# The last two output slots of one node group and the first two hidden slots of the next share their places in the schedule

## What was changed

With `OVERLAP = 2`, slots 0 and 1 keep their ticks (26 and 27 of a unit) and slots 2 to 47 come two slot places later, that is about three ticks. Slots 46 and 47 of a group so fall on the same ticks as slots 0 and 1 of the next: at each tick the older group's slot is issued first, which gives the order 45, 46, 0', 47, 1', and then three ticks without a slot before 2'. The wait of slot 0 for all the adds of the group before is replaced by one for each bank, and slot 47 (bank 7) waits until ScalarE has read slot 0' out of bank 7. The copy of the expert weights (`prob`) moves from tick 27 to tick 30 on VectorE. After the last unit the order is 45, 0', 1', 46, 47.

```diff
--- before.py
+++ after.py
@@ -1652,7 +1652,7 @@
         "pe": {"transpose": 15, "logits": 19, "shares": 27, "share_T": 31},
         "act": {"deviation": 8, "transpose": 16, "split": 20, "softmax": 23},
         "dve": {"bias": 0, "last_add": 2, "attention": 4, "stats": 6, "norm": 11, "softmax": 21, "split": 22,
-                "shares": 25, "prob": 27, "share_T": 29, "biased": 33}}
+                "shares": 25, "prob": 30, "share_T": 29, "biased": 33}}
     LATE = {"sync": 1, "pe": 0, "act": 0, "dve": 1}
     FIRST_SLOT = 26
     OWN_LOAD = 17
@@ -1758,9 +1758,11 @@
                  "prob": SLOTS - 1}
 
 
+        OVERLAP = 2
+
         def slot_tick(k):
 
-            return FIRST_SLOT + CHUNKS * k // SLOTS
+            return FIRST_SLOT + CHUNKS * (k if k < OVERLAP else k + OVERLAP) // SLOTS
 
 
 
@@ -1815,14 +1817,19 @@
                 if ordered and c < LAST_CHUNKS:
                     edge(UNITS, c, True)
                 for tick, _, what, back in plan:
-                    if tick == c and not (back == 1 and isinstance(what, int)) and not isinstance(what, tuple):
+                    if tick == c and not (back == 1 and isinstance(what, int) and what >= OVERLAP) \
+                            and not isinstance(what, tuple):
                         planned(UNITS, what, back, 1 if back == 0 else GT)
-            for group, tiles in ((UNITS - 1, GT), (UNITS, 1)):
-                for k in range(slots_of_group(tiles)):
-                    part(group, tiles, k)
-                    for p in AHEAD:
-                        if group < UNITS and AHEAD[p] == k:
-                            part(group + 1, 1, p)
+            for k in range(OVERLAP, SLOTS):
+                if k == SLOTS - OVERLAP:
+                    for first in range(OVERLAP):
+                        part(UNITS, 1, first)
+                part(UNITS - 1, GT, k)
+                for p in AHEAD:
+                    if AHEAD[p] == k:
+                        part(UNITS, 1, p)
+            for k in range(OVERLAP, slots_of_group(1)):
+                part(UNITS, 1, k)
 
         @block.sync
         def _(sp):
@@ -2215,18 +2222,24 @@
                     if k == 0:
                         pe.wait_ge(s_wlo, NW)
                         pe.wait_ge(s_xlo, grp * KC + KC)
-                        pe.wait_ge(s_ya, 1 + grp * GT * X)
                     if not isinstance(k, int):
                         return
                     kind, m, e, c, bank = list(products_of(tiles))[k]
                     done_before = 1 + grp * GT * X
+                    follows = not (isinstance(grp, int) and grp == 0)
                     if kind == "hidden":
                         if m == 1 and c == 0:
                             pe.wait_ge(s_hlo, grp * CH + rank[(0, e, KC - 1)] + 1)
                         if bank == 6 and e >= 1:
                             pe.wait_ge(s_ya, done_before + (e - 1) * tiles + min(2, tiles))
+                        if bank == 6 and e == 0 and follows:
+                            pe.wait_ge(s_ya, done_before - GT + 2)
                         if bank == 7 and e >= 2:
                             pe.wait_ge(s_ya, done_before + (e - 1) * tiles)
+                        if bank == 7 and e < 2 and follows:
+                            pe.wait_ge(s_ya, done_before - GT if e == 0 else done_before)
+                        if m == 0 and c == 1 and e == 0 and follows:
+                            pe.wait_ge(s_hhi, (grp - 1) * CH + rank[(1, X - 1, 0)] + 1)
                         if m == 0 and c == 1 and e >= 1:
                             pe.wait_ge(s_hhi, grp * CH + rank[(1, e - 1, 0)] + 1)
                         cols = slice(c * P, (c + 1) * P)
@@ -2243,7 +2256,7 @@
                         elif e + 1 < X:
                             pe.wait_ge(s_hhi, grp * CH + rank[(0, e + 1, 0)] + 1)
                         else:
-                            pe.wait_ge(s_ya, done_before + e * tiles)
+                            pe.wait_ge(s_hhi, (grp + 1) * CH + rank[(0, 0, 0)] + 1)
                         for q in range(2 * c, min(2 * c + 2, tiles)):
                             toks = slice(q * P, (q + 1) * P)
                             mm = split_product(ps[:, bank, (q % 2) * F:(q % 2 + 1) * F],
```

## What the kernel has to compute

```python
xn = layernorm(x + gat2(elu(gat1(layernorm(x)))))      # x: 6250 x 256
w  = softmax(mean(xn, axis=0) @ Wr + br)               # here the batch is 1: one weight row per node
h  = relu(bn1(einsum('bfd,edh->bfeh', xn, W1) + b1))   # 8 experts, 256 -> 256
h  = relu(bn2(einsum('bfeh,ehk->bfek', h, W2) + b2))   # 256 -> 256
y  = einsum('bfeh,ehd->bfed', h, Wo) + bo              # 256 -> 256
out = x + einsum('bfed,fe->bfd', y, w)
```

## The kernel as it stood

| what | value |
|---|---|
| measured time, median of 3 | 2806.84 us (2805.7 to 2809.31) |
| profiled execution: time / span | 2804.41 us / 2802.2 us |
| mean granted TensorE clock | 0.83 of full speed |
| busy share of the span: PE, DVE, ACT, POOL | 67%, 55%, 31%, 61% |
| 2000 to 2100 us (mixture stage): PE, DVE, ACT, POOL busy us | 91.10, 63.11, 46.74, 64.80; granted clock 0.97 |
| 2700 to 2802 us (end, no edges): PE, DVE, ACT, POOL busy us | 83.68, 29.96, 43.68, 0.00; granted clock 0.67 |
| the chain that ended last: PE, DVE, POOL, ACT | 40%, 5%, 3%, 1% of the span |

### Its profile

One profiled execution on the slowest core, in us unless ns is written; L12 is line 12 of the kernel. 1 busy time (PEld: TensorE's weight loads), 2 busy tenths in 40 slices (PEclk: granted clock), 3 DMA queues, 4 the chain that ended last, 5 costly groups with the idle time before them and its releaser, 6 DMA issues.

```text
span 2802.2 us, 47585 instructions
## 1 busy us (share of the span) xinstructions
PE 1888.0 (67%) x15111; PEld 1210.4 (43%) x15111; DVE 1546.5 (55%) x3853; ACT 866.0 (31%) x1975; POOL 1705.0 (61%) x1736
## 2 busy tenths in 40 slices
PE   1724444454444444441388999989989999899888
PEld 1412221222212222220156666666666666666677
DVE  6845555555555555543456666566565665665552
ACT  1411111111111111111134445445444454454563
POOL 0067777777777777756776757557567565575100
PEclk9957666667666676675689999999999999999995
DMA  3445555555555555545644444444444444444100
GB/s 77 153 119 141 140 138 138 138 137 140 138 140 138 140 138 138 137 103 170 173 129 125 118 116 118 117 114 114 120 124 112 118 118 113 118 115 116 40 1 11
DMA packets 170185, 335.44 MB, mean 120 GB/s; under 512 B 36726, under 2 KB 115144, under 8 KB 170053
## 3 DMA queue, kind: packets, MB, share of 16 engines
q0 software_dynamic: 82176, 228.89, 31.7%
q1 hardware_dynamic: 86836, 104.51, 12.6%
q10 hardware_dynamic: 1060, 0.86, 0.1%
HBM read 314.33 MB, written 20.64 MB: 120 GB/s over the span
## 4 chain that ended last, share of the span: by engine, by line
PE 40%; DVE 5%; issue 4%; POOL 3%; ACT 1%; DMA 1%; DVEq 1%; ACTq 0%; POOLq 0%
PE ps L2171 29%; PE ps L1063 7%; POOL m_gathered_rows L834 3%; DVE m_xr L2146 1%; DVE m_h_lo L2132 1%; ACT m_h_hi L1982 1%; PE ps L2211 1%; PE ps L1042 1%; PE ps L2199 1%; DMA m_gathered_rows<-node_rows,m_gather_index 1%; PE ps L2192 0%; DVE m_onehot L962 0%; DVE m_onehot L978 0%; ACT m_h_f L1980 0%; DVE m_xr L2066 0%
## 5 line engine op out<-in xcount | busy, mean ns | idle before, releaser
L834 POOL DMA_INDIRECT m_gathered_rows<-node_rows,m_gather_index x856 | 876.7, 1024 | 470.2 <-issue 241.7
L834 POOL DMA_INDIRECT gathered_rows_e<-node_rows,gather_index_e x856 | 824.5, 963 | 267.3 <-issue 233.0
L1063 PE MATMUL ps<-gathered_rows_e,onehot_e 128*32 128x260 f32 x3578 | 370.3, 561 | 246.5 <-DVE gathered_rows_e L944 246.5
L1980 ACT ACTIVATE m_h_f<-ps,m_bn_t,m_bn_s 128x512 f32<-128x512 f32 (+1 forms) x416 | 313.5, 754 | 707.6 <-PE ps L2171 700.5
L2132 DVE TENSOR_TENSOR m_h_lo<-m_h_f,m_h_hi 128x512 fp32r<-128x512 f32 (+1 forms) x416 | 272.8, 659 | 459.0 <-ACT m_h_hi L1982 458.6
L1982 ACT ACTIVATE m_h_hi<-ps,m_bn_t,m_bn_s 128x512 fp32r<-128x512 f32 (+1 forms) x416 | 310.5, 746 | 0.0
L1063 PEld LDWEIGHTS ps<-gathered_rows_e,onehot_e 128*32 128x32 f32 x3578 | 136.3, 147 | 386.3 <-issue 350.2
L1063 PE MATMUL ps<-m_gathered_rows,m_onehot 128*32 128x257 f32 x3578 | 281.1, 411 | 24.3 <-DVE m_onehot L978 24.3
L923 DVE TENSOR_TENSOR e_sum_e<-gathered_rows_e,adm_e 128x28 f32<-128x28 f32 (+1 forms) x123 | 23.1, 188 | 483.7 <-DMA gathered_rows_e<-node_rows,gather_index_e 483.7
L1042 PE MATMUL ps<-table_now_e,onehot_t_e 128*128 128x24 bf16 x1024 | 46.6, 178 | 311.9 <-DVE onehot_t_e L903 304.5
L944 DVE TENSOR_TENSOR gathered_rows_e<-gathered_rows_e,ps 128x1820 f32<-128x1820 f32 (+1 forms) x123 | 249.7, 2030 | 0.3 <-ACT ps L859 0.3
(11 more groups left out here) (231 smaller groups left out, 2905.7 us busy)
## 6 DMA issues: line engine op xcount, KB each, us to landing
place_rows_e<-edge_places SPq DMA_DIRECT2D x123, 224.0 KB
m_place_rows<-edge_places SPq DMA_DIRECT2D x123, 224.0 KB, 3.5
gathered_rows_e<-node_rows,gather_index_e POOLq DMA_INDIRECT x856
m_gathered_rows<-node_rows,m_gather_index POOLq DMA_INDIRECT x856
node_rows<-acc SPq DMA_DIRECT2D x49, 132.0 KB, 1.9
node_rows<-acc SPq DMA_DIRECT2D x49, 129.0 KB
m_own<-node_rows SPq DMA_DIRECT2D x12, 516.0 KB
inp_f<-in_x_dram SPq DMA_DIRECT2D x48, 128.0 KB, 2.0
```

Of the source, the lines that this page charges most:

```text
L834: nc.gpsimd.indirect_dma_start(ring[:, c % RING, :], None, rows_dram, bass.IndirectOffsetOnAxis(idx[:, c // HALF, c % HALF:c % HALF + 1], ...
L1063: mm = nc.tensor.matmul(ps[strip, tile % 2, 0:W], onehot[:, jb % 2, slot, j, :], ring[:, chunk_of(tile, j, r) % RING, 0:W], start=j not in ...
L1980: nc.scalar.activation(h_f[:, r % 2, 0:T], product, ACT.Relu, bias=shift, scale=scale).then_inc(s_hf, 1)
```

## Expected

TensorE was taken to set the pace in the loop units. Savings of 24 us (units) plus 4 us (end) less 2 us (first unit) gave 26 us, hence 2781 us, range 2766 to 2799 us.

## Measured

Change in run time: -0.51%.

The changed kernel takes 2791.79 us (median of 5, 2789.39 to 2794.89) against 2806.24 us for the kernel before on the same chip: ratio 0.9949, 95% interval 0.9934 to 0.9963, some 14 us less. A second measurement on another chip gave 2790.47 against 2811.08 us, ratio 0.9929 (0.9913 to 0.9946), some 21 us less, so the gain is known to several us only.

A forecast was written before the change was run, and what follows sets the result against it.

The forecast's parts named there:

- 2 us at the start: First loop unit: loses some 2 us because work moves out of it, counted against the gain.
- The term of the end: After the last unit: single-tile slots 0' and 1' fill 2.16 us, 0.88 us of adds leave; 4 us saved, an estimate.
- Two of the pieces: At the end: slots 0' and 1' fill the 2.16 us before slot 46; 0.88 us of adds no longer precede 0'.
- The term of the units: Ten loop units: 1.06 + 1.69 - 0.35 = 2.4 us saved in each, 24 us in all.
- The steps on single waits: Between groups: 3.02 us before slot 46 stays, 1.06 before 0' and 1.69 before 2' go, 0.35 before 47 is new.
- The rival in which the kernel gets slower: Loop back edge: wait grows 3.5 us, slot 47 waits 1.46; 2 to 3 us lost a unit, 2825 us; slower 0.06.

## Review

### Why the total was near and its parts were wrong

The prediction had 24 us from the loop units and 4 us from the end, less 2 us at the start: 26 us, 2781 us. Measured were 14 us, 2791.79 us, inside the range of 2766 to 2799 us. That it came so near is luck: two terms were wrong by some 20 us or more each, with opposite signs.

**The main cause of the measured gain is the clock at the end of the kernel.** Before the change TensorE stood idle 2.33, 1.06 and 1.31 us within eleven microseconds between the last full group and the single tile. Its granted clock fell to 0.50 (1.2 GHz) and stayed there for the last 53 us. With slots 0 and 1 of the tile ahead of the last output slots, one wait of 1.03 us is left, the clock stays at 1.00 (2.4 GHz), and the stretch of the single tile takes 33.7 us instead of 52.5. That is 19 of the 24.6 us by which the end got shorter; nearly all of the rest lies at the hand-over itself (slot 44 of the last full group to slot 2 of the tile: 13.8 us before, at a mean clock of 0.85, and 8.2 us after, at 1.00). With the old end put back alone, the kernel took 2818.5 us against 2811.0 us before the change; with the new end alone, 2787.4 us; with the old order kept and 27 dummy matmuls (matmuls whose result nobody reads) in its waits, 2795.0 us, with the single tile at 34.1 us.

**The term of the end was mis-sized by 20 us.** It counted the waits (about 4 us) at the price of idle time and never asked at which clock the 228 matmuls behind them run. The profile of the kernel before showed it: a granted clock of 0.67 from 2700 to 2802 us. Two of the pieces were right: slots of the tile do fill most of the wait before slot 46, and slot 0 no longer waits for the adds.

**The term of the units, 2.4 us each, failed.** The steps on single waits held: the 1.06 us before slot 0 and the 1.69 us before slot 2 went, slot 46 kept its wait (3.02 to 2.82 us), and slot 47 waits 0.15 us for ScalarE where 0.35 us were forecast. But the wait before slot 2 went by the later ticks, not by the order: with slot 2 at its old tick it was 1.69 us again. Three things were left out:

- The three empty ticks bring TensorE to the bias product of tick 31 before VectorE has copied the transposed weights: 1.26 us, new in each unit, and gone when the slots went back to their old ticks.
- Behind the back edge the waits changed their places but stayed, 2.73 and 0.40 us before and 2.95 and 0.91 us after in one unit; on average over the eight they grew by some 0.4 us a unit. VectorE, on which TensorE waits there, starts no instruction for 2.9 us before and 3.0 us after, and the profile shows nothing that it waits for; why, stays open. In all TensorE is idle only 1.1 us less in a unit (74.9 us in eight units before, 65.9 after).
- The time at half clock grew. The trace's clock record sums to 38 us in eight units before and 88 us after. Before, the clock fell in each of the eight units at the wait before slot 46 and in three of them behind the back edge; after, in each at slot 46, in seven behind the back edge, and in each behind the new wait of 1.26 us. And TensorE is busy 15.5 us longer for the same matmuls, 1.9 us a unit. That ate the 1.1 us and 0.8 us more: a unit takes 113.4 us instead of 112.6.

That the waits cost clock is shown: with dummy matmuls in three waits of each loop unit of the changed kernel the clock was 1.00, a unit took 109.3 us and the kernel 2756.2 us instead of 2790.5. But the sum of idle time alone does not set it: with slots 2 to 45 back at their old ticks TensorE was idle 66.8 us in eight units and ran 58 us at half clock, against 74.9 us idle and 38 us at half clock before the change. Why no fall followed the waits of 1.06 and 1.69 us in these units of the kernel before, where the new one of 1.26 us is followed by one, stays open.

What the shift of three ticks costs is measured as well: with slots 2 to 45 at their old ticks and the order of issue as changed, the ten units took 1123.0 us instead of 1127.5 to 1130.4 in three executions, and the kernel 2782.2 us instead of 2790.5. The order alone, then, is worth little or nothing in the loop (1123.7 to 1126.2 us with the old loop, in three executions); its worth is at the end.

The Trainium skill says in "TensorE: Matmul & The Clock Gate", section "Loop structure matters more than you think", that the loop nest determines whether matmuls stay warm, that is, at the higher clock. This case agrees: the same 228 matmuls took 52.5 or 33.7 us by the order of a few slots ahead of them. The same page, in "HAM oscillation — how this bites in real kernels", takes the penalty as half of the time spent throttled. Here it was nearly that for the single tile (busy 51.1 us at half clock, 29.3 us at full, 43% less), and less in the loop (15.5 us more busy for 54 us more of busy time at half clock, 29%); the measured shares decide.

The rival in which the kernel gets slower, at 2825 us, named the back edge as its place. The waits there grew by 0.4 us and not by 3.5 us, but the loop did get slower, by 0.8 us a unit where the rival had 2 to 3.

### What to carry to other kernels

Before pricing a wait of TensorE, read the granted clock of the matmuls behind it: a few microseconds of waits cost 19 us here because a clock that fell never came back before the end. Price a reordering by idle time and by time at half clock, stretch by stretch; taking out 1.1 us of idle time a unit bought nothing here, as the time at half clock grew with it. Where order can't fill a wait, dummy matmuls into a free bank can pay, as 24 a unit did (34 us of 2790).

### What the hardware showed that was not expected

- A nearly full TensorE can stay at 1.2 GHz: 51.1 of 52.5 us busy and a granted clock of 0.50 throughout, with matmuls of 128 and 256 columns. The same matmuls, once at 2.4 GHz, stayed there at 29.3 of 33.7 us busy.
- In the end of the kernel before the clock fell at 2732.2 us, behind a wait of 2.33 us, came back at 2735.6 and fell again at 2739.1 us, for good, behind a wait of 1.06 us and inside the one of 1.31 us. None of them is long: behind the wait of 3.02 us in each loop unit the clock fell too, and came back within a few us each time.
- More matmuls made the kernel faster twice: 27 in all at the end of the old kernel, 16 us; 24 a unit in the changed kernel, 34 us.
